# Halves of the score maxima on GpSimd in place of VectorE, in an attention and feed-forward layer on 8 cores

**Profile.** How to read it: one execution, slowest core, us unless ns; L and a number is a source line. 1 busy time by engine, 2 the same in 40 slices (tenths; PEclk the granted TensorE clock), 3 DMA queues, 4 the chain that set the end, 5 groups by cost and what they waited for, 6 DMA issues and landing times.

```text
span 124.8 us, 2125 instructions; the slowest of 8 cores (123.4 to 124.8 us)
## 1 busy us (share of the span) xinstructions
PE 103.5 (83%) x708; PEld 75.1 (60%) x708; DVE 94.4 (76%) x215; ACT 69.6 (56%) x137; POOL 42.3 (34%) x75
## 2 busy tenths in 40 slices
PE   5554978989778897989999998997995999999910
PEld 2124967879667542767755685654652688889700
DVE  5439699967996899999999689997587244647462
ACT  4050577856677998968863399978760122305100
POOL 7823189988959206991000000000004400000020
PEclk9975699999999999999999999999999999999998
DMA  3999999999999999997100000000000000000002
GB/s 82 173 288 295 295 305 288 298 311 331 339 323 315 328 323 401 330 340 257 51 0 0 0 0 5 0 3 0 5 0 0 5 8 0 0 0 0 0 0 84
DMA packets 3900, 18.04 MB, mean 145 GB/s; under 512 B 688, under 2 KB 1456, under 8 KB 2992
## 3 DMA queue, kind: packets, MB, share of 16 engines
q0 software_dynamic: 720, 11.01, 27.0%
q1 hardware_dynamic: 3168, 6.87, 19.5%
HBM read 17.62 MB, written 0.26 MB: 143 GB/s over the span
## 4 chain that ended last, share of the span: by engine, by line
PE 49%; DVE 27%; DMA 9%; issue 6%; ACT 4%; SPq 2%; DVEq 0%; POOL 0%; ACTq 0%
PE bank L961 29%; PE score L961 15%; DMA x_sb<-x 9%; DVE score L799 8%; DVE stats L725 3%; PE score L977 3%; SPq L475 2%; DVE xn L756 2%; DVE wq_lo L765 2%; PE bank L977 2%; DVE m_hl L805 2%; DVE xT_lo L783 2%; DVE k_st L779 1%; ACT k_st L647 1%; DVE m_hl L807 1%
## 5 line engine op out<-in xcount | busy, mean ns | idle before, releaser
L526 POOL TENSOR_TENSOR rstd<-var_eps,expo 128x1 f32<-128x1 f32 x12 | 8.1, 672 | 65.1 <-DVE var_eps L733 65.1
L799 DVE CUSTOM_DVE_ANT_0 score<-score,mask_sb 128x512 f32<-128x512 f32 (+3 forms) x32 | 25.7, 847 | 1.7 <-PE score L961 1.6
L668 ACT ACTIVATE prob<-bank 128x512 f32<-128x512 f32 (+2 forms) x40 | 19.9, 558 | 5.6 <-PE bank L961 4.6
L961 PE MATMUL bank<-no_data 128*128 128x512 bf16 x45 | 14.1, 434 | 2.7 <-issue 1.4
L961 PE MATMUL bank<-qT,kT 128*128 128x512 f32 (+3 forms) x64 | 15.7, 336 | 0.5 <-ACT qT L660 0.2
L961 PE MATMUL score<-kT,qT 128*128 128x512 f32 (+1 forms) x48 | 15.3, 399 | 0.8 <-DVE rowmax L799 0.3
L961 PEld LDWEIGHTS bank<-qT,kT 128*128 128x128 f32 x64 | 10.7, 191 | 3.4 <-ACT prob L668 1.7
L977 PE MATMUL bank<-ident_sb,xn 128*128 128x128 f32 x36 | 6.5, 309 | 7.1 <-DVE xn L756 4.5
L977 PEld LDWEIGHTS bank<-ident_sb,xn 128*128 128x128 f32 x36 | 4.3, 154 | 9.7 <-DVE xn L756 6.5
L681 ACT ACTIVATE looked<-w_gu_first 128x1024 bf16<-128x1024 f32 x9 | 9.5, 1057 | 0.2
L961 PEld LDWEIGHTS score<-kT,qT 128*128 128x128 f32 x48 | 7.3, 190 | 3.7 <-issue 3.4
(11 more groups left out here) (141 smaller groups left out, 241.9 us busy)
## 6 DMA issues: line engine op xcount, KB each, us to landing
w_gu_first<-ffn_gu POOLq DMA_DIRECT2D x3, 2048.0 KB, 14.7
w_down<-ffn_down POOLq DMA_DIRECT2D x1, 3584.0 KB, 21.1
x_sb<-x SPq DMA_DIRECT2D x8, 256.0 KB, 10.7
wq_raw<-w_q SPq DMA_DIRECT2D x1, 1024.0 KB, 10.7
wo_raw<-wo SPq DMA_DIRECT2D x1, 1024.0 KB, 14.6
w_gu_last<-ffn_gu POOLq DMA_DIRECT2D x1, 1024.0 KB, 11.6
gate_sc<-gate_scale SPq DMA_DIRECT2D x1, 896.0 KB, 11.8
wkv_raw<-w_kv SPq DMA_DIRECT2D x1, 512.0 KB, 6.1
```

Source lines behind the costliest of these rows:

```text
L526: nc.gpsimd.tensor_tensor(rstd[:, slot:slot + 1], var_eps[:, slot:slot + 1], expo[:], ALU.pow).then_inc(rstd_ready, 1)
L668: nc.scalar.activation(prob[:, g % CG, PROB_AT[b]:PROB_AT[b + 1]], bank[SHIFTED[turn % 3]][:, ST_FIRST[b]:ST_FIRST[b] + ST_WIDTH[b]], ACT. ...
L799: op = nc.vector.tensor_tensor_reduce(sc, sc, mask_sb[:, S - width:S], 1.0, -3 * BIG, ALU.add, ALU.max, rowmax[:, g, qb:qb + 1])
L961: return nc.tensor.matmul(o, l, r, start=start, stop=stop)
```

**Timings so far.**

| what | before |
|---|---|
| median of 3 runs | 127.06 us |
| the profiled execution: its own time | 126.66 us |
| its span on the slowest core | 124.8 us |
| spans of the 8 cores | 123.4 to 124.8 us |
| TensorE matmul busy | 103.5 us (83%) |
| VectorE busy | 94.4 us (76%) |
| ScalarE busy | 69.6 us (56%) |
| GpSimd busy | 42.3 us (34%) |
| chain that ended last: TensorE / VectorE / ScalarE / GpSimd | 49% / 27% / 4% / 0% |
| of it, the two lines that write `m_hl` | 2% (L805) and 1% (L807) |

**Task.**

```python
q, k, v = project(layernorm(x)); q, k = rope(q), rope(k)
logits = where(causal, q @ k.T / sqrt(16), min)
attn   = softmax(logits)
y      = x + layernorm((attn @ v) @ Wo.T)
h      = silu(gate(layernorm(y))) * up(layernorm(y))
out    = y + layernorm(down(h))
```

**Patch.** The item MP leaves VectorE's list for GpSimd's, with the same two operations and the same semaphores. GpSimd's four splits of wo, which stood together ahead of the score stage, now stand one each behind the MP of groups 2 to 5.

```diff
@@ -151,7 +151,7 @@
-    pool += [("LATE",), ("GU", 3), ("DOWN",)] + [("WO_SPLIT", h) for h in range(GQ)]
+    pool += [("LATE",), ("GU", 3), ("DOWN",)]
@@ -175,9 +175,8 @@
-    dve.append(("MP", 0))
     score(1, 3)
-    dve.append(("MP", 1))
+    pool += [("MP", 0), ("MP", 1)]
     pe.append(("WARM", 2, TURNED[0]))
     for g in range(NKV):
         if g > 1:
@@ -193,7 +192,9 @@
         if g:
             score(g + 1, 1)
             if g + 1 < NKV:
-                dve.append(("MP", g + 1))
+                pool.append(("MP", g + 1))
+            if g <= GQ:
+                pool.append(("WO_SPLIT", g - 1))
@@ -232,7 +233,7 @@
-MP_AT = {it: k for k, it in enumerate(it for it in DVE_STEPS if it[0] == "MP")}
+MP_AT = {it: k for k, it in enumerate(it for it in POOL_STEPS if it[0] == "MP")}
@@ -581,6 +582,13 @@
+                elif kind == "MP":
+
+                    g = item[1]
+                    pool.wait_ge(max_ready, max(S_AT["S", g, part] for part in SCORE_PARTS) + 1)
+                    nc.gpsimd.tensor_copy(m_hl[:, g, :, 0], rowmax[:, g]).then_inc(mhi_ready, 1)
+                    pool.wait_ge(mhi_ready, MP_AT[item] + 1)
+                    nc.gpsimd.tensor_tensor(m_hl[:, g, :, 1], rowmax[:, g], m_hl[:, g, :, 0].bitcast(F32), ALU.subtract).then_inc(mlo_ready, 1)
@@ -798,13 +806,6 @@
-                elif kind == "MP":
-
-                    g = item[1]
-                    dve.wait_ge(max_ready, max(S_AT["S", g, part] for part in SCORE_PARTS) + 1)
-                    nc.vector.tensor_copy(m_hl[:, g, :, 0], rowmax[:, g]).then_inc(mhi_ready, 1)
-                    dve.wait_ge(mhi_ready, MP_AT[item] + 1)
-                    nc.vector.tensor_tensor(m_hl[:, g, :, 1], rowmax[:, g], m_hl[:, g, :, 0].bitcast(F32), ALU.subtract).then_inc(mlo_ready, 1)
```

**Outcome.** Slower: a run takes 1.4% more time than it did.

The changed kernel takes 129.0 us (median of 4 runs, 128.91 to 129.45) against 127.09 us before (median of 4 runs): a ratio of 1.0135, 95% interval 1.0087 to 1.0182 (the two medians alone would give 1.015). The change makes the kernel 1.35% slower. Its profiled execution took 128.91 us, with a span of 127.1 us on the slowest core.

The account below looks back on a forecast made before the run. The score stage was held to be bound by VectorE's queue up to the M of group 2, then by a loop through TensorE, VectorE and the halves. Terms: -0.5 + 0.6 = +0.1 us, giving 127.1 us, between 126.3 and 128.0.

Parts of the forecast that it names:

- a cost that goes away: First halves of groups 1 and 2 on VectorE, 0.85 and 0.63 us while GpSimd split wo: that slowing goes too.
- The way to the slower side: GpSimd needs 0.4 us per operation, held up beside VectorE's maxima; M of five groups 0.4 us later each: 128.3 us.
- A longer loop at groups 3, 6 and 7, +0.6 us: Score stage: two GpSimd operations, their step and two handovers take 0.75 to 0.85 us, delaying each M 0.25 to 0.3 us.
- VectorE's freed 0.35 us per group is idle time: Score stage: time freed on VectorE wins nothing, for VectorE then waits for TensorE.
- The gain of 0.5 us at the M of group 2: Up to the M of group 2, where VectorE's queue sets the pace: that M, at 55.48 us, comes 0.5 us earlier.
- the 0.4 us from VectorE's reading the scores of group 2 sooner: Score product ends at 50.90 us, VectorE began to read it at 51.28 us: 0.38 us to win.
- The 0.1 us from shorter halves: Halves of group 2 took from 54.50 to 55.34 us; GpSimd's should take about 0.75 us: 0.1 us more gained.

**Why the prediction was wrong.**

The prediction was 127.1 us, between 126.3 and 128.0 us: 0.5 us gained up to the M of group 2, and 0.6 us lost to a longer way through GpSimd at groups 3, 6 and 7. The kernel took 129.0 us. The step that failed is group 7: it was given some 0.3 us of added latency, and it cost a stop of 2.18 us and then a halved clock.

**The main cause, which the prediction left out.** It followed what leaves VectorE's list and what enters GpSimd's, but not what then starts on VectorE beside it. In VectorE's list the halves of group 7 were followed by its looks at `w_down`, instructions of 1.22 us that read the weights for their largest square, with both inputs in SBUF. Once the halves had left the list, the first look started 0.20 us ahead of them, and each of GpSimd's two operations waited out one look: 1.06 and 1.08 us where 0.19 and 0.20 us are enough. TensorE stopped for 2.18 us (0.52 us before), and its granted clock then fell from 1.0 to 0.5 for some 7 us. With the halves of group 7 alone put back on VectorE the kernel took 125.08 us (ratio 0.982 to the kernel before); with all of them on GpSimd and the looks held until they are done, 125.31 us (0.985); with only the halves of group 7 moved to GpSimd and the rest as before, 131.51 us (1.0308).

**What could have been read before.** The kernel before showed such a wait the other way round: the halves on VectorE took 0.85 and 0.63 us in place of 0.17 us while GpSimd split wo. The prediction used this only as a cost that goes away. GpSimd's own rows showed it too. Its third split of wo took 2.35 us beside a look, and the other three 1.27 to 1.30 us:

```profile
52.20 1.21 DVE L816 CUSTOM_DVE_ANT_0 looked_dve<-w_gu_first 128x1024 bf16<-128x1024 f32 x1
52.20 2.35 POOL L590 TENSOR_TENSOR wo_lo<-wo_raw,wo_hi 128x512 fp32r<-128x512 f32 x1
```

The Trainium skill's "SBUF — State Buffer", section "SBUF: two separate sides", says that a VectorE instruction with two SBUF inputs and a GpSimd instruction that reads SBUF exclude each other, and that whichever starts first has the shared pair of ports for the whole instruction while the other fully blocks. By that rule the trace after the change agrees: the looks started 0.20 us ahead, and GpSimd's two operations ended 0.04 and 0.06 us behind the ends of the looks.

**The way to the slower side.** As its strongest way to a longer time the prediction had GpSimd held up beside VectorE's maxima, in five groups by 0.4 us, for 128.3 us. Beside maxima it was never held up: 0.19 and 0.20 us in groups 0 to 6. The engine that was named was right; the instruction beside it was not.

**The clock.** No term of the sum had it. It is the larger part of the loss: some 2.3 us by the ratios and 2.75 us in the traces, against 1.3 and 1.73 us for the stop itself. When six matmuls that compute nothing of use were put into the stop, which left GpSimd and the M as late as with the change, the kernel took 126.78 us (ratio 0.9953) and the clock stayed at 1.0 behind the stop on all cores. The Trainium skill says in "TensorE: Matmul & The Clock Gate", section "What's actually happening", that "the default state is throttled, and activity releases the throttle"; the run with the filled stop agrees that activity keeps the clock up. A stop need not cost it: in the profiled run one core of eight, with the same 2.17 us, kept 1.00 from 62 to 98 us and ended at 124.4 us. The slowest of eight sets the time, and in all four runs of the changed kernel its span was 127.1 to 127.7 us.

**A longer loop at groups 3, 6 and 7, +0.6 us.** The prediction added 0.25 to 0.3 us for each M that waits for its halves. The size was wrong. GpSimd takes 0.19 and 0.20 us for its operations, not the 0.26 us and more that were taken from another tiny operation, and from the start of the halves to the M it is 0.61 us in group 3, 0.09 us more than VectorE's 0.52 us in group 7. From M to M, group 3 came 0.23 us sooner than before, group 6 0.06 us later, and group 7, with the looks held, 0.16 us sooner.

**"VectorE's freed 0.35 us per group is idle time".** This was wrong as well. Between the M of groups 2 and 3 it took 3.55 us before and 3.32 us after. In the kernel before, TensorE's score product at 56.63 us followed 0.1 us after the end of VectorE's accumulator read, which frees the score buffer:

```profile
56.39 0.14 DVE L799 DVE_READ_ACCUMULATOR2_ANT rowmax<- 128x1 f32 x1
...
56.63 0.59 PE L961 MATMUL score<-kT,qT 128*128 128x512 f32 x2
```

After the change this read came 0.38 us sooner behind the M of group 2, and the product 0.88 us behind it in place of 1.15 us. By these rows VectorE was in the loop through the buffers too, not only through the halves; no run tested this by itself.

**The gain of 0.5 us at the M of group 2** was right in kind and too small: 0.73 us. Of its two parts, the 0.4 us from VectorE's reading the scores of group 2 sooner came out (0.37 us). The 0.1 us from shorter halves measured 0.37 us: from their start to the M it was 0.98 us before and 0.61 us after. By group 6 the lead was 1.15 us, and in the two kernels without the collision the M of group 7 came 1.28 and 1.42 us earlier. These kernels were 1.5% and 1.8% faster, about 1.9 and 2.3 us, 0.6 to 0.9 us more than the lead in the traces. Part of it may be that the profiled execution of the kernel before was a short one: its slowest core's span was 124.8 us, and in the 13 later runs of that kernel 125.0 to 126.5 us. That this is the whole of it isn't shown. How the lead divides between the work taken off VectorE and the end of the waits beside wo's splits was not separated either.

**What to carry to other kernels.**

When an operation moves to another engine, look at what becomes its new neighbour: the item that follows it in the old list now runs beside it. If the two engines can hold each other up, a tiny operation can cost what is left of the instruction beside it, five times its own length here. A wait of the other engine on the tiny one took this away, at no cost that the times showed. And price a stop of TensorE with what comes behind it: here the stop cost 1.3 to 1.7 us and the clock 2.3 to 2.8 us.

**What was not expected of the hardware.**

- GpSimd's 128x4 operations took 0.19 and 0.20 us, against 0.17 us on VectorE. For this size GpSimd was hardly slower.
- The same stop of 2.2 us left the mean clock of the 7 us behind it at 1.00 on one core, 0.76 to 0.79 on four and 0.51 to 0.57 on three, in one execution of one program.
- VectorE can be the one that waits: in the kernel before with group 7 alone on GpSimd, one look on the slowest core took 2.01 us in place of 1.22 us, beside a split of wo that had started 0.34 us ahead of it.
